# In-place seeds and quotients between two graph layers, and ScalarE's logarithms in runs of five and eight

**Profile.** How to read it: one execution, slowest core, us unless ns; L and a number is a source line. 1 busy time by engine, 2 the same in 40 slices (tenths; PEclk the granted TensorE clock), 3 DMA queues, 4 the chain that set the end, 5 groups by cost and what they waited for, 6 DMA issues and landing times.

```text
span 2281.1 us, 63259 instructions
## 1 busy us (share of the span) xinstructions
PE 2003.9 (88%) x15342; PEld 1794.7 (79%) x15343; DVE 1989.7 (87%) x3852; ACT 1361.5 (60%) x3479; POOL 1641.3 (72%) x1735
## 2 busy tenths in 40 slices
PE   1899999999999999999559999999899999899996
PEld 0788888787788878878558888888888888888885
DVE  7889998998899989989568888888888888888886
ACT  2566666666666666666644555555555555555555
POOL 4777777777777777777527777777777777777772
PEclk9999999999999999999777999999999999999998
DMA  7444444444444444443023333333333333333322
GB/s 208 116 134 133 136 130 128 132 133 134 132 136 128 131 131 133 135 131 111 5 69 62 60 59 58 59 59 59 58 59 58 59 58 58 60 58 59 59 59 67
DMA packets 338046, 214.22 MB, mean 94 GB/s; under 512 B 169981, under 2 KB 304502, under 8 KB 337990
## 3 DMA queue, kind: packets, MB, share of 16 engines
q0 software_dynamic: 53248, 112.57, 20.2%
q1 hardware_dynamic: 282190, 99.72, 17.4%
q10 hardware_dynamic: 2552, 1.28, 0.2%
HBM read 201.37 MB, written 10.29 MB: 93 GB/s over the span
## 4 chain that ended last, share of the span: by engine, by line
POOL 49%; issue 22%; DMA 13%; DVE 8%; PE 4%; ACT 3%; POOLq 1%; SPq 0%; DVEq 0%; ACTq 0%
POOL msg L624 26%; POOL ring_h L590 22%; DMA ring_h<-h_dram,meta_g 10%; DMA msg<-wx_dram,meta_g 3%; DVE sums L1011 2%; DVE seg_max L1016 2%; ACT banks L756 2%; PE sums L1263 1%; DVE onehot L995 1%; DVE prod L1162 1%; POOL ring_h L614 1%; POOL diff L612 1%; DVE diff L929 0%; PE banks L1340 0%; DMA nodes<-in_x 0%
## 5 line engine op out<-in xcount | busy, mean ns | idle before, releaser
L624 POOL DMA_INDIRECT msg<-wx_dram,meta_g x832 | 791.8, 952 | 293.1 <-issue 246.7
L590 POOL DMA_INDIRECT ring_h<-h_dram,meta_g x832 | 788.6, 948 | 261.3 <-issue 248.1
L1263 PE MATMUL sums<-onehot,prod 128*128 128x128 f32 x3296 | 679.8, 290 | 14.2 <-issue 6.1
L1263 PE MATMUL sums<-onehot,wgt 128*128 128x128 f32 x3296 | 665.9, 285 | 0.0
L1263 PEld LDWEIGHTS sums<-onehot,prod 128*128 128x128 f32 x3296 | 528.4, 202 | 47.6 <-issue 47.0
L1263 PEld LDWEIGHTS sums<-onehot,wgt 128*128 128x128 f32 x3296 | 529.2, 202 | 0.0
L725 ACT ACTIVATE acc<-sums 128x1022 f32 x410 | 419.5, 1023 | 0.3
L756 ACT ACTIVATE banks<-ring_h 128x512 f32<-128x512 f32 x208 | 125.1, 602 | 319.8 <-DMA ring_h<-h_dram,meta_g 319.8
L1272 PE MATMUL banks<-beta_ident,msg 128*128 128x128 f32 x1664 | 242.6, 290 | 79.8 <-DVE msg L1034 78.5
L1283 PEld LDWEIGHTS sums<-neg_ident,seg_max 128*128 128x128 f32 x1664 | 219.0, 192 | 99.8 <-issue 99.8
L1272 PEld LDWEIGHTS banks<-beta_ident,msg 128*128 128x128 f32 x1664 | 203.8, 193 | 108.4 <-issue 92.4
(11 more groups left out here) (165 smaller groups left out, 2804.9 us busy)
## 6 DMA issues: line engine op xcount, KB each, us to landing
msg<-in_edge_attr SPq DMA_DIRECT2D x207, 256.0 KB, 3.0
flags<-flag_dram SPq DMA_DIRECT2D x52, 512.2 KB
ring_h<-h_dram,meta_g POOLq DMA_INDIRECT x832
msg<-wx_dram,meta_g POOLq DMA_INDIRECT x832
window<-wx_dram SPq DMA_DIRECT2D x832, 2.0 KB
wx_dram<-msg SPq DMA_DIRECT2D x13, 272.0 KB, 2.4
nodes<-in_x SPq DMA_DIRECT2D x6, 512.0 KB, 6.8
h_dram<-acc SPq DMA_DIRECT2D x12, 256.0 KB
```

Source lines behind the costliest of these rows:

```text
L590: pool.indirect_dma_start(hg[:, s % HRING, b, :], None, h_dram, bass.IndirectOffsetOnAxis(ap=meta_g[:, s, b:b + 1], axis=0)).then_inc(L0[" ...
L624: pool.indirect_dma_start(msg[:, s, b, :], None, wx_dram, bass.IndirectOffsetOnAxis(ap=meta_g[:, s, b:b + 1], axis=0)).then_inc(L1["gather ...
L1263: ins = pe.matmul(where[:, j, bass.ds(off, P)], what[:, slot, b, :], onehot[:, s, b, :], start=(b == 0), stop=(b == GB - 1), skip_group_ch ...
```

**Starting point.**

- time, median of 3 runs: 2282.91 us (2282.8 to 2283.63)
- profiled execution, its time and its span: 2282.86 us, 2281.1 us
- busy: TensorE, VectorE, ScalarE, GpSimd: 88%, 87%, 60%, 72%
- granted TensorE clock, 1112 to 1128 us: 0.61
- 1128 to 1147 us: 0.59
- 1147 to 1160 us: 0.63
- 1160 to 1187 us: 0.88
- 1187 to 1230 us: 0.63
- 1230 to 1260 us: 0.94
- chain that ended last, over the whole span: GpSimd 49%, issue 22%, DMA 13%, VectorE 8%, TensorE 4%, ScalarE 3%

**Task.**

```python
h = relu(layernorm(x))
# layer 0: softmax over the edges of a node, per feature
msg = h[src] + edge_attr
e = exp(msg * beta - m[dst])
denom = segment_sum(e, dst)
agg = segment_sum(msg * e, dst) / denom[dst]     # the division is done once per node
x = x + agg @ H + bias + h
# between the layers
h = relu(layernorm(x))
# layer 1: the same with 4 heads, on h @ W.T, then elu
x = x + elu(layer1(h))
```

**Patch.** The function `logs(b)`, which gives the place of a batch's logarithms, moves to where all engines' programs see it. The seed of a batch is written over its logarithms, and the quotient over the seed, so neither uses `ring_h`, and ScalarE's wait for `mid_out` is gone. ScalarE's order changes: five logarithms and five seeds first, not four; then the other eight logarithms in parts of three, three and two, with one `lift_near0` ahead of each part; then, for each of the other eight batches, the `lift_near0` of two batches back and the seed. The arithmetic is the same.

```diff
--- before.py
+++ after.py
@@ -331,6 +331,11 @@
             eng.tensor_tensor(tiles, tiles, bias_all[:, :].rearrange("p (a d) -> p a d", a=1).to_broadcast([P, t, D]),
                               ALU.add).then_inc(done, 1)
 
+        def logs(b):
+            if b < RING:
+                return onehot[:, b, :, :].rearrange("p b n -> p (b n)")
+            return log_rows[:, (b - RING) * GE:(b - RING + 1) * GE]
+
         def extent(b):
             return (1, LAST) if b == NBAT - 1 else (GB, P)
 
@@ -605,7 +610,7 @@
 
             def near0(b):
                 w = LAST if b == NBAT - 1 else GE
-                seed = ring_h[:, b % HRING, 0:w]
+                seed = logs(b)[:, 0:w]
                 pool.wait_ge(mid_seed, b + 1)
                 if b >= 2:
                     pool.wait_ge(mid_lifted, b - 1)
@@ -696,11 +701,6 @@
                 act.activation(meta_t[:, lo:hi, :, GB:2 * GB].bitcast(F32), table(half, 2 + half), ACT.Copy
                                ).then_inc(key_out, 1)
 
-
-            def logs(b):
-                if b < RING:
-                    return onehot[:, b, :, :].rearrange("p b n -> p (b n)")
-                return log_rows[:, (b - RING) * GE:(b - RING + 1) * GE]
 
             def merge(g, s, use, k, read_out, where=own_sums):
                 if not (isinstance(g, int) and g == 0):
@@ -779,9 +779,7 @@
             def seed0(b):
                 w = LAST if b == NBAT - 1 else GE
                 act.wait_ge(mid_log, b + 1)
-                if b >= HRING:
-                    act.wait_ge(mid_out, b - HRING + 1)
-                act.activation(ring_h[:, b % HRING, 0:w], logs(b)[:, 0:w], ACT.Exp, scale=-1.0).then_inc(mid_seed, 1)
+                act.activation(logs(b)[:, 0:w], logs(b)[:, 0:w], ACT.Exp, scale=-1.0).then_inc(mid_seed, 1)
 
             def lift_near0(b):
                 w = LAST if b == NBAT - 1 else GE
@@ -790,19 +788,23 @@
                     act.wait_ge(mid_agg, b - HRING + 1)
                 act.activation(bank[b % HRING][:, 0:w], diff[:, b % 2, 0:w], ACT.Copy).then_inc(mid_lifted, 1)
 
-            for b in range(HRING):
+            for b in range(5):
                 log0(b)
-            for b in range(HRING):
+            for b in range(5):
                 seed0(b)
-            for b in range(HRING - 1):
-                lift_near0(b)
-            for b in range(HRING, NBAT):
+            lift_near0(0)
+            for b in range(5, 8):
                 log0(b)
-            lift_near0(HRING - 1)
-            for b in range(HRING, NBAT):
+            lift_near0(1)
+            for b in range(8, 11):
+                log0(b)
+            lift_near0(2)
+            for b in range(11, NBAT):
+                log0(b)
+            for b in range(5, NBAT):
+                lift_near0(b - 2)
                 seed0(b)
-                if b > HRING:
-                    lift_near0(b - 1)
+            lift_near0(NBAT - 2)
             lift_near0(NBAT - 1)
 
             act.wait_ge(normed, 2)
@@ -1088,7 +1090,7 @@
                 w = LAST if b == NBAT - 1 else GE
                 dve.wait_ge(mid_quot, b + 1)
                 dve.wait_ge(mid_lifted, b + 1)
-                rows = ring_h[:, b % HRING, 0:w]
+                rows = logs(b)[:, 0:w]
                 dve.scalar_tensor_tensor(rows, bank[b % HRING][:, 0:w], 2.0, rows, ALU.subtract, ALU.mult).then_inc(mid_agg, 1)
 
             def finish0(b):
@@ -1315,7 +1317,7 @@
                 pe.wait_ge(mid_agg, b + 1)
                 for i in range(t):
                     ins = pe.matmul(sums[0:rows, b % 2, 0, i * D:(i + 1) * D],
-                                    ring_h[:, b % HRING, i * P:i * P + rows], phm_neg[:, :], start=True, stop=True)
+                                    logs(b)[:, i * P:i * P + rows], phm_neg[:, :], start=True, stop=True)
                 ins.then_inc(mid_out, 1)
 
             straight(NBAT, [(0, layer_out)])
```

**Effect.** About level: a run takes 0.2% less time than it did.

The changed kernel takes 2278.37 us (median of 11 runs, 2276.26 to 2280.9), the kernel before 2282.91 us (11 runs, 2281.48 to 2284.6). That is 4.54 us less; the ratio is 0.998, with a 95% interval of 0.9973 to 0.9988. That the kernel is faster is shown by the times; by how much, only to 2.7 to 6.2 us (the interval, taken of 2282.91 us). Where the saving comes from has to be read from the traces, in which the durations of the stage between the layers repeat to some hundredths of a microsecond.

A forecast was written before the change was run, and what follows sets the result against it. The prediction took GpSimd to set the pace between the layers. Its fifth batch starting at 1122.84 instead of 1127.47 us, one extra logarithm of 0.55 us included, saves 4.6 us: 2282.9 - 4.6 = 2278.3 us, range 2275.3 to 2281.3.

The forecast's parts named there:

- faster and same nearly even: Whole kernel: 0.20% faster, just on the bound; faster 0.49, within 0.2% 0.46, slower 0.05.
- The gap closes: Between the layers: a fifth seed fills GpSimd's 5.14 us idle time; seed six ready at 1124.9 us, 0.3 us early.
- the eight logarithms and three more lifts: ScalarE before seed six: seven logarithms at 0.55, one at about 0.3, three lifts at 0.58, together 5.9 us, to 1123.0.
- One logarithm more ahead of the first seed: ScalarE's first run: one more logarithm costs 2.19/4 = 0.55 us, so GpSimd starts at 1113.24 us.
- What is saved: GpSimd's fifth batch starts at 1122.84 instead of 1127.47 us: 4.6 us saved.
- It passes on to the end: After GpSimd's last batch: VectorE does its share in 2.40 us a batch, and layer 1 keeps the 4.6 us saving.
- The way it could have ended slower: Table making and layer 1's start: TensorE's clock rises later, giving back 4.6 us and 5 more, 2288 us; slower 0.05.
- the fifth seed as what fills the gap: ScalarE between the layers: a fifth seed made before the lifts fills GpSimd's idle 5.14 us.

**Why the prediction was right.**

The main cause: between the layers GpSimd sets the pace, and it stood idle for 5.14 us ahead of its fifth batch, since ScalarE had first to serve lifts (the copies of GpSimd's `diff` to PSUM), two of which waited for GpSimd, then load the table of Ln, take nine logarithms and load the table of Exp. The change lets logarithms run while GpSimd makes what the next lift needs, and gives GpSimd a fifth seed to live on. The waits, the loads and the logarithms stand in ScalarE's timeline of the kernel before, with the time it stood idle in brackets:

```profile
1116.21 0.60 ACT L791 ACTIVATE banks<-diff 128x512 f32<-128x512 f32 x1 [1.55 <-POOL diff L612]
1118.61 0.60 ACT L791 ACTIVATE banks<-diff 128x512 f32<-128x512 f32 x1 [1.80 <-POOL diff L612]
1119.22 1.28 ACT L777 ACT_TABLE_LOAD   x1
1120.52 2.19 ACT L777 ACTIVATE onehot<-acc 128x512 f32<-128x512 f32 x4
1122.61 2.35 ACT L777 ACTIVATE msg<-acc 128x512 f32<-128x512 f32 x5
1124.87 0.58 ACT L791 ACTIVATE banks<-diff 128x512 f32<-128x512 f32 x1
1125.47 1.28 ACT L784 ACT_TABLE_LOAD   x1
1126.76 1.15 ACT L784 ACTIVATE ring_h<-onehot 128x512 f32<-128x512 f32 x2
```

The gap is 0 in the trace after, and the stage from the first logarithm to GpSimd's last product is 39.04 - 34.37 = 4.67 us shorter; the kernel is 4.54 us faster (2282.91 to 2278.37 us).

How close the whole time came, 2278.3 us forecast and 2278.37 us measured, is in part luck: the interval of the saving is 2.7 to 6.2 us, and single stages outside the change differ by 0.5 us and more between profiles (the start by 0.56 us in this pair). At 0.199% the saving lies just within the 0.2% where the prediction had faster and same nearly even.

Point by point:

- **The gap closes.** The sixth seed was forecast to be there 0.3 us before GpSimd needs it. It came 0.80 us before. The mis-sized term is that of the eight logarithms and three more lifts, put at 5.9 us, which took 1123.03 - 1117.56 = 5.47 us. It counted each whole logarithm at 0.55 us and each lift at 0.58 us, while back-to-back operations in this trace start 0.52 us apart (a lift at 1119.13, the next logarithm at 1119.65 us), and the short logarithm took less than the 0.3 us allowed. With the forecast's sizes the answer was the same.
- **A condition that it did not work out.** Lifts later in ScalarE's order can hold GpSimd up as well, since `diff` has places for two batches: GpSimd's fourth batch may start only when the second lift is done. In the trace after, that lift ends at 1119.13 + 0.58 = 1119.71 us and the fourth batch starts at 1120.95 us, so 1.24 us were to spare, and nothing waited.
- **One logarithm more ahead of the first seed.** Forecast 0.55 us; GpSimd starts 4.72 us after the first logarithm, before 4.21 us, so 0.51 us.
- **What is saved.** Forecast 4.63 us at the fifth batch (1127.47 - 1122.84); 4.67 us by the trace at the end of the stage.
- **It passes on to the end.** VectorE kept up with 2.40 us a batch: where it waited for nothing in the trace after, its Newton steps `quotient0` start 2.16 us apart (1130.91 and 1133.07 us). From GpSimd's last product to the first `hn` both traces have the same time (9.86 and 9.85 us). Layer 1 with the end took 1093.80 us before and 1093.69 us after. That these agree to 0.11 us is one pair of profiles: in two other kernels with the same work in layer 1, the one with five seeds first and the eight logarithms in one piece and the one with the in-place writing and the old order, it took 1095.02 and 1095.76 us. With the gap partly put back, to 2.25 us, by running the eight logarithms in one piece, the kernel took 2280.5 us, 1.88 us less than before and not 4.5.
- **The way it could have ended slower.** A later rise of TensorE's clock that costs several microseconds did not come about. The stage that makes layer 1's table took 29.92 us before and 30.15 us after, and layer 1 did not give the saving back.

The prediction gives the fifth seed as what fills the gap, and does not price the split of the logarithms by the lifts by itself. The runs part what it took as one, and give the larger share to the split. With five seeds first but the eight logarithms in one piece, behind three lifts, a gap of 2.25 us was left and the stage was 2.40 us shorter than before. The in-place writing alone left the time where it was (2283.5 us, ratio 1.0001, interval 0.9992 to 1.001, gap 5.15 us). The new order alone, with the ring of four kept, four seeds first and the nine other logarithms split by lifts, took 2278.83 us, left a gap of 1.11 us and made the stage 4.02 us shorter. In-place writing matters only as room for one more seed, and the net of that in the traces is 35.02 - 34.37 = 0.65 us, which lies within the noise of the medians.

Changes of ScalarE's table stand in that gap too. In the trace each change costs one load of 1.28 us and nothing beside it: the last logarithm of the first run ends at 1109.04 + 2.71 = 1111.75 us, the load starts at 1111.76 and the first seed at 1113.05 us. The Trainium skill, page "ScalarE: Activation LUTs", section "What ACT_TABLE_LOAD costs", gives about 1283 ns for the load, with which the trace agrees, and about 1380 ns of drain on top, 2.66 us in all, of which this trace shows nothing; the measurement decides. By that figure the two changes between fourth and fifth seed would have cost 5.3 us, an estimate, where the trace before has 2.6. That Ln and Exp need different tables is not shown: the traces show a load at each change between them in these programs, and no run tried one table for both, which might shorten the gap as well.

**What to carry to other kernels.**

Look at the engine that sets the pace of a stage, for the one long idle time in its timeline, and then at the engine that released it: did that one idle itself a little earlier, waiting for a result of the first? Two engines that wait for each other in turn are a place to put independent work between the waits, not ahead of or behind them. A deeper ring, or places of one's own for every batch, is worth something only where it allows a piece of work to be moved; here a new order within the old ring had 4.02 of the 4.67 us that the stage gained.

A saving of 0.2% on a kernel whose single runs vary by 0.2% can be forecast and explained by the trace of one stage. Whole times need many runs: 11 of each kernel were enough to show 4.5 us, and not enough to show 1.9 us (with the eight logarithms in one piece, ratio 0.9993, interval 0.9984 to 1.0002).

**What the runs showed of the hardware.**

The profiles differ in TensorE's granted clock in the 4 us in which the making of layer 1's table gets going. In the 4 us from the first `hn` on it is 0.50 in all five kernels, with TensorE busy for 1.9 us of them. The rows are the 4 us after these; the columns are the window, its length, the busy time and number of instructions of TensorE (matmul), TensorE (weight load), VectorE, ScalarE and GpSimd, the granted clock, the DMA share and GB/s. First the kernel after, then the one with five seeds first and the eight other logarithms in one piece:

```profile
1157.30:1161.30 4.00, 4.00 (x21) 4.00 (x20) 1.68 (x4) 3.21 (x9) 0.00 (x0) 0.54 0.00 0
```

```profile
1158.50:1162.50 4.00, 3.88 (x27) 3.65 (x26) 2.32 (x5) 3.83 (x11) 0.00 (x0) 0.81 0.00 0
```

At a mean of 0.54, nearly all at 1.2 GHz, TensorE does 21 matmuls; at 0.81, a good part at 2.4 GHz, 27. All five kernels, whose work from here on is the same:

| kernel | clock in these 4 us | first `hn` to the first gather | layer 1 and the end | both |
|---|---|---|---|---|
| before | 0.60 | 29.92 | 1093.80 | 1123.72 |
| the change | 0.54 | 30.15 | 1093.69 | 1123.84 |
| in-place writing, old order | 0.81 | 29.09 | 1095.76 | 1124.85 |
| five seeds first, eight logarithms in one piece | 0.81 | 29.13 | 1095.02 | 1124.15 |
| ring of four, nine logarithms split | 0.57 | 30.00 | 1094.18 | 1124.18 |

The clock that rose earlier goes with a table made 0.8 to 1.1 us sooner, but nothing of it reached the end: in the same two profiles layer 1 took 0.8 to 2.1 us longer than in the other three. With the table making the sums are 1124.85 and 1124.15 us there, 1123.72 to 1124.18 us in the others. Why is not shown. Each is one profile of its kernel, so whether a kernel always has its clock rise at the same place, or whether it changes from run to run, stays open too.
